# Scale stores waited for at another place, and text denominators of the last two attention groups summed on TensorE

### Which function is being tuned?

```python
IMG, TXT = 768, 256                       # image tokens first, then text tokens
img_img = (i < IMG) & (j < IMG) & (i // 256 == j // 256)     # three blocks of 256
txt_img = (i >= IMG) & (j < IMG)
txt_txt = (i >= IMG) & (j >= IMG) & (i >= j)
scores  = where(mask, q @ k.T * scale, -inf)
x = x + softmax(scores) @ v @ Wo + bo     # q from layernorm(x); k, v from ctx
w_q = clip(round(w / s), -128, 127) * s   # s = max|row of w| / 127, for w_gate, w_up, w_down
x = x + fq(silu(xq @ w_gate_q.T) * (xq @ w_up_q.T)) @ w_down_q.T
```

### Which lines change?

The scale tile and its semaphore are made in the outermost scope, so that they outlive the projection block. The wait for the three scale stores moves from the end of the projection block to the load of the scales in the output stage. In attention groups 14 and 15 (`FOLDED = NGRP - 2`) GpSimd adds tiles in pairs and cuts tiles 6 and 7, and no longer adds text halves. There TensorE multiplies the ones by the text half of each pair and by tiles 6 and 7.

```diff
-        FA, FS, FI = s.sb("row_max", [P, FJ + 1]), s.sb("row_scale", [P, NCH, FJ + 1]), s.sb("row_inverse", [P, FJ + 1])
+        FA, FS, FI = s.sb("row_max", [P, FJ + 1]), K.fs, s.sb("row_inverse", [P, FJ + 1])
...
-                    sp.dma_start(gu_scales[u]..., FS[0:FP, u::2, 0:FJ]).then_inc(fsc, 16)
-                sp.dma_start(d_scales..., FS[0:DP, :, FJ]).then_inc(fsc, 16)
+                    sp.dma_start(gu_scales[u]..., FS[0:FP, u::2, 0:FJ]).then_inc(K.fsc, 16)
+                sp.dma_start(d_scales..., FS[0:DP, :, FJ]).then_inc(K.fsc, 16)
             sp.wait_ge(fst, 32 * (NCH + 1))
-            sp.wait_ge(fsc, 48)
...
+        FOLDED = NGRP - 2
...
-                if c == 1 and i:
+                if c == 1 and 0 < i <= FOLDED:
                     pool.wait_ge(tden, i)
                 pool.tensor_tensor(PP[u % 2][:], PR[2 * c % 4][:], PR[(2 * c + 1) % 4][:], ALU.add).then_inc(paired, 1)
                 pool.wait_ge(paired, u + 1)
-                if c:
+                if c and i < FOLDED:
                     text = PP[u % 2][:, :, SIT:]
                     pool.tensor_tensor(text, text, PP[1 - u % 2][:, :, SIT:], ALU.add).then_inc(folded, 1)
...
-                pool.wait_ge(cutd, 2 * i + n + 1)
-                pool.tensor_tensor(text, text, probs, ALU.add).then_inc(folded, 1)
-                pool.wait_ge(folded, FOLDS * i + 3 + n)
+                if i < FOLDED:
+                    pool.wait_ge(cutd, 2 * i + n + 1)
+                    pool.tensor_tensor(text, text, probs, ALU.add).then_inc(folded, 1)
+                    pool.wait_ge(folded, FOLDS * i + 3 + n)
...
-                    else:
+                    elif was_i < FOLDED:
                         act.wait_ge(folded, FOLDS * was_i + 3 + was_kt - IMG // P)
...
-                        act.wait_ge(tden, i + 1)
+                        if i < FOLDED:
+                            act.wait_ge(tden, i + 1)
+                        else:
+                            act.wait_ge(pvdone, NKT * (i + 1))
                         out_copy(3, TB, tfree, i)
...
+                if i >= FOLDED and not wi:
+                    op = denominators(TB, p, slice(0, wt))
                 op.then_inc(pvdone, 1)
...
+                w = cols.stop - cols.start
-                    op = pe.matmul(bank[j * DH:(j + 1) * DH, 256:512], K.ones[:], sums[:, j, cols], start=False, stop=True,
+                    op = pe.matmul(bank[j * DH:(j + 1) * DH, 512 - w:512], K.ones[:], sums[:, j, cols], start=False, stop=True,
...
                         pe.wait_ge(paired, 3 * i + kt // 2 + 1)
+                        if i >= FOLDED:
+                            denominators(TB, PP[(3 * i + kt // 2) % 2], slice(SIT, 512))
                         denominators(IB, PP[(3 * i + kt // 2) % 2], slice(0, SIT)).then_inc(iden, 1)
-                    if kt == NKT - 1:
+                    if kt == NKT - 1 and i < FOLDED:
                         pe.wait_ge(folded, FOLDS * (i + 1))
                         denominators(TB, PP[(3 * i + 2) % 2], slice(SIT, 512)).then_inc(tden, 1)
...
                 if n == 5:
+                    sp.wait_ge(K.fsc, 48)
                     with nc.allow_non_contiguous_dma(reason="1408 scales of rows, twice"):
...
+        K.fs, K.fsc = s.sb("ffn_row_scale", [P, NCH, FJ + 1]), s.sem("ffn_scales_stored")
```

More of the change, by code:

```diff
@@ L118, in project @@
                                                              "row_inverse_done"))
-        frnd, fgu, fq, fst, fsc = (s.sem(n) for n in ("ffn_rounded", "gate_up_quantised", "ffn_quantised", "ffn_stored", "ffn_scales_stored"))
+        frnd, fgu, fq, fst = (s.sem(n) for n in ("ffn_rounded", "gate_up_quantised", "ffn_quantised", "ffn_stored"))
         blk = s.block()
@@ L205, in _ @@
                 for u in range(2):
-                    sp.dma_start(gu_scales[u].rearrange("(b p j) -> p b j", p=FP, j=FJ), FS[0:FP, u::2, 0:FJ]).then_inc(fsc, 16)
-                sp.dma_start(d_scales.rearrange("(s p) -> p s", p=DP), FS[0:DP, :, FJ]).then_inc(fsc, 16)
+                    sp.dma_start(gu_scales[u].rearrange("(b p j) -> p b j", p=FP, j=FJ), FS[0:FP, u::2, 0:FJ]).then_inc(K.fsc, 16)
+                sp.dma_start(d_scales.rearrange("(s p) -> p s", p=DP), FS[0:DP, :, FJ]).then_inc(K.fsc, 16)
             sp.wait_ge(fst, 32 * (NCH + 1))
-            sp.wait_ge(fsc, 48)
         @blk.gpsimd
```

### What did one profiled run look like?

The page is one execution under the profiler, slowest core; times in us unless marked ns, Lnnn a source line. Parts: engine busy times, 40 slices in busy tenths (PEclk is TensorE's granted clock), DMA queues, the critical chain, the costliest instruction groups (busy, mean ns, idle before and its releaser), DMA issues. The chain is left out here.

```text
span 1205.8 us, 18169 instructions
## 1 busy us (share of the span) xinstructions
PE 1067.0 (88%) x6495; PEld 704.8 (58%) x6518; DVE 759.2 (63%) x1312; ACT 518.7 (43%) x885; POOL 650.1 (54%) x355
## 2 busy tenths in 40 slices
PE   5999999999159999999999998409999499999798
PEld 4888888888136566666666664206666244444343
DVE  5666555664058757777777771024998577777785
ACT  3322222322104657776676667221220355654553
POOL 2443445532524979999999999713444212200273
PEclk9999999999657989999999999758999699999899
DMA  5978767766497968886888600283999534200776
GB/s 209 313 256 261 219 225 260 265 187 208 126 210 166 233 146 182 180 190 147 183 182 191 148 23 29 69 259 92 278 278 255 142 131 166 70 1 1 286 255 210
DMA packets 128748, 218.02 MB, mean 181 GB/s; under 512 B 29223, under 2 KB 54567, under 8 KB 127464
## 3 DMA queue, kind: packets, MB, share of 16 engines
q1 hardware_dynamic: 128680, 217.12, 63.9%
HBM read 134.76 MB, written 77.74 MB: 176 GB/s over the span
## 5 line engine op out<-in xcount | busy, mean ns | idle before, releaser
L619 ACT ACTIVATE a_probs<-a_st 128x512 f32<-128x512 f32 (+2 forms) x512 | 233.6, 535 | 127.3 <-PE a_st L734 95.9
L580 POOL TENSOR_TENSOR a_prob_sums<-a_probs 128x2048 f32<-128x2048 f32 x48 | 220.0, 4584 | 51.7 <-ACT a_probs L619 42.5
L659 DVE TENSOR_REDUCE a_max<-a_work 128x2 f32<-128x512 f32 x192 | 123.2, 684 | 58.0 <-PE a_work L705 57.8
L734 PE MATMUL a_st<-a_q_stack,a_k_stack 97*128 97x512 f32 x384 | 147.8, 428 | 8.1 <-DMA a_q_stack<-a_max_rows 4.2
L705 PE MATMUL a_work<-a_k_stack,a_q_stack 96*128 96x256 f32 x384 | 85.8, 318 | 37.1 <-DMA a_q_stack<-q_split 37.1
L710 PE MATMUL a_work<-a_k_stack,a_q_stack 96*128 96x512 f32 (+1 forms) x256 | 115.3, 464 | 0.0
L656 DVE CUSTOM_DVE_ANT_0 a_masked_scores<-a_work,kept_mask 128x384 f32<-128x384 f32 (+1 forms) x128 | 79.5, 621 | 53.1 <-PE a_work L710 53.0
L705 PEld LDWEIGHTS a_work<-a_k_stack,a_q_stack 96*128 96x128 f32 x384 | 70.4, 206 | 58.8 <-DMA a_q_stack<-q_split 37.8
L659 DVE TENSOR_REDUCE a_max_parts<-a_work 128x1 f32<-128x512 f32 x128 | 88.0, 688 | 24.9 <-PE a_work L710 21.0
L1301 POOL TENSOR_TENSOR d_out<-d_out,kept_ffn_x 128x512 f32<-128x512 f32 x28 | 42.6, 1547 | 97.7 <-DVE d_out L1328 97.7
L224 POOL TENSOR_SCALAR p_x<-p_x,p_neg_mean,p_rstd 128x512 f32<-128x512 f32 x32 | 28.1, 889 | 123.3 <-DVE p_rstd L329 123.3
(11 more groups left out here) (172 smaller groups left out, 2275.1 us busy)
## 6 DMA issues: line engine op xcount, KB each, us to landing
a_k_stack<-k_split SPq DMA_DIRECT2D x48, 512.0 KB, 8.1
a_q_stack<-q_split SPq DMA_DIRECT2D x48, 512.0 KB, 14.1
kept_ffn_x<-x_scratch SPq DMA_DIRECT2D x14, 1024.0 KB, 7.9
p_c<-in_ctx_dram SPq DMA_DIRECT2D x8, 1024.0 KB, 8.7
p_x<-in_x_dram SPq DMA_DIRECT2D x8, 1024.0 KB, 10.9
v_scratch<-p_v_stage SPq DMA_DIRECT2D x16, 512.0 KB, 9.0
k_split<-p_stage_hi SPq DMA_DIRECT2D x16, 512.0 KB, 4.1
k_split<-p_stage_lo SPq DMA_DIRECT2D x16, 512.0 KB, 5.0
```

Of the source, the lines that this page charges most:

```text
L580: pool.tensor_tensor(PP[u % 2][:], PR[2 * c % 4][:], PR[(2 * c + 1) % 4][:], ALU.add).then_inc(paired, 1)
L619: act.activation(PR[kt % 4][:, j, 0:w], STB[:, n % NST, 0:w], ACT.Exp, scale=SCALE).then_inc(edone, 1)
L659: dve.tensor_reduce(out, src, AX.X, ALU.max).then_inc(wfree, 1)
L734: op = pe.matmul(out.rearrange("p (c t) -> p c t", t=SIT), keys, q, start=True, stop=True)
```

### How long did it take before?

| | before |
|---|---|
| time, median of 3 | 1208.06 us (1207.03 to 1208.68) |
| profiled execution: time, span | 1207.62 us, 1205.8 us |
| TensorE busy | 1067.0 us, 88% of the span |
| VectorE busy | 759.2 us, 63% |
| GpSimd busy | 650.1 us, 54% |
| ScalarE busy | 518.7 us, 43% |
| GpSimd, adding tiles in pairs (L580) | 220.0 us, 48 of 4584 ns |
| GpSimd, adding text halves (L584) | 76.2 us, 32 of 2380 ns |
| ScalarE, exponentials (L619) | 233.6 us, idle 127.3 us before them |

### What happened to the run time?

Faster: a run takes 1.1% less time than it did.

The changed kernel took 1195.26 us (median of 4 runs, 1194.54 to 1197.51) beside 1207.8 us for the kernel before (median of 4, one run more than in the section on the time before): a ratio of 0.9892, 95% interval 0.987 to 0.9914. The profiled execution has a span of 1194.0 us where it had 1205.8 us, so 11.8 us can be looked for in the two traces.

The account below looks back on a forecast made before the run. It took SyncE's scale-store wait to bound the projections' end and GpSimd to bound attention's end. Terms: 1208.1 - 9 - 7 = 1192, added passes net zero; predicted 1192.3 us, range 1189 to 1198.

Parts of the forecast that it names:

- The end of attention: Last groups of attention: without GpSimd's text additions the last text bank copy comes near 768 us, not 775.19: minus 7 us.
- The added TensorE passes further up: Groups 14 and 15: about six more passes, plus 2.4 us, against ScalarE's shorter waits for GpSimd, minus 2: net zero.
- The passage from projections to attention: Projections' end: scale-store wait moved away, stack loads and first matmul start about 9.4 us earlier: minus 9 us.
- The way to a slower kernel: Load completions queue behind scale stores, GpSimd's pair additions still set attention's end, only added passes count: 1210.5 us; slower: 0.01.
- The milder form of it: Passage into attention: only part of the slower case holds, half of the 9.4 us is lost: 1197 us, called likelier.

### Why was the prediction right, and which term was too large?

The main cause of the outcome, 1207.8 to 1195.26 us, is two waits taken off the path. In the traces 6.6 us of the 11.8 us come from the end of attention, where GpSimd's additions of text halves held back the last copy, and 5.4 us from the passage into attention, where every engine waited for three small stores (8.1 us earlier at the first load, 2.7 us given back by slower loads). Together they are 0.2 us more than the whole; small differences elsewhere make that up. With the denominators changed alone the kernel took 1204.07 us beside 1209.98 us for the kernel before, with the wait moved alone 1204.36 us: 5.9 and 5.6 us, which add up to the whole within their intervals.

**The end of attention (forecast minus 7): right.** The reading was that GpSimd's additions of text halves hold back the last copy of the text bank. It stood 9.96 us behind TensorE's last full tile of values and stands 2.86 us behind it now, 7.1 us less; group 15 fell from 24.40 to 17.43 us, and to the same 17.43 us with this part of the change alone.

**The added TensorE passes further up (forecast net zero): right to 0.5 us.** Group 14 grew from 23.01 to 23.39 us, and the stretch of group 15 up to that last full tile from 14.44 to 14.57 us. The step set six more passes (plus 2.4 us) against waits for GpSimd that go away (minus 2 us). Only the balance was measured; no run has the one without the other.

**The passage from projections to attention (forecast minus 9, measured minus 5.4): right in kind, too large.** This is the mis-sized term. The step read: the loads start about 9.4 us earlier "on idle DMA engines, and the first matmul with them". Both halves of it were too large.

The start came only 8.1 us earlier, because the block's end now waits 1.3 us for the large weight store ahead of the scale stores; in two more executions with the stores left in flight it waited 1.9 and 2.0 us. That large store was itself held up: the first stack load was issued 4.7 us after it in the two kernels that issue the scale stores later, and 5.4 to 6.3 us after it in the three executions with the scale stores right behind it.

And the idle engines did not give their ordinary rate. With the scale stores not yet landed, the stack loads moved 1.04 MB instead of 1.51 MB in their first 8 us, the first of them landed 8.4 instead of 5.1 us after its issue, the first matmul came 20.5 instead of 17.6 us after the first issue, and 2.7 us were given back. With the scale stores issued in the middle of attention and the loads starting 0.75 us earlier still, it was 1.50 MB, 5.1 us and 17.7 us again, which shows that the stores in flight slow the loads, not the early start. From the first stack issue to the copy of the second group's text bank, where the steady beat of the groups begins, it took 109.8 to 110.2 us in the four kernels without such stores in flight, and 111.7 to 112.6 us in the three executions with them.

**The way to a slower kernel** (later completions queue behind the scale stores, and nothing is won) was half true. Completions do queue: with the scale stores in another engine's queue just ahead of a large store, the wait for that large store grew from 3.5 to 9.6 us. And in the changed kernel the first stack load landed at 327.0 us, 10.1 us after the last scale store's issue, about when that store itself would land by the kernel before (9.4 and 10.4 us in two executions). But the first matmul waits for the last of the first stacks, some 18 us after the first issue and so after that moment. What reached it was by these rows the slower rate, which the estimate of 2.3 us for the missing 0.47 MB nearly covers; the two effects were not separated by a run.

The milder form of it, half of the 9.4 us lost and 1197 us, is what came closest: 4.0 us of them were lost. That the time lies in the range of 1189 to 1198 us owes something to the session as well. In a later one the changed kernel took 1199.24 us, beside 1210.66 us for the kernel before. The gain was 12.5 us at first and 11.4 us then, where 16 were forecast.

What stays open is why the rate falls: these runs show that it does while the small stores' landing is pending and their packets are no longer moving, but not where in the path of a transfer.

### What carries over to other kernels?

An idle resource beside a wait is not proof that the wait's full length can be had: ask what is still pending on it, and size the overlap by the first thing that will share it. Here tiny scattered stores cost 9.4 us when waited for alone. Left in flight at the seam they cost 3.4 us against the run that issued them in the middle of attention (0.7 us of a later start and 2.7 us of slower loads), and in the middle of attention they made one group 3.7 us longer: moving them on gained nothing.

Where one helper engine's sums trail the last tile of a stage, move them to the engine that is idle there, for the last rounds alone: two groups of sixteen gave 6.6 us. TensorE's price is by estimate 3.1 us of work (seven passes of 0.44 us more than before in the two groups; its busy figure, in which some records are missing, rose by 2.1 us), and little of it showed in the time.

### What did the runs show of the hardware?

- Three stores of 5.5, 5.5 and 2.0 KB in pieces of 16 and 4 bytes kept their issuer waiting 9.4 us (10.4 us in another execution) after the last issue, though the DMA engines had moved the bytes within about 1.5 us of it. The Trainium skill ("DMA: Bandwidth & Descriptors", section "Latency and other measured facts") gives HBM an access latency of up to 2 us at high load; this landing was several times that, with the engines idle.
- Loads issued behind these stores before they would have landed moved 0.95 to 1.04 MB in their first 8 us (three executions), where they moved 1.46 to 1.51 MB in the five other kernels, and the first of them landed after 8.4 to 8.6 us instead of 5.1 to 6.8.
- A store's completion was held up by small stores issued on another engine's queue: 9.6 us instead of 3.5 us.
- Issuing the same three stores took SyncE 2.8 us at the end of the projections, 5.5 us in the steady beat of attention (526.74 to 532.20 us; one group was 3.7 us longer in that run), and 13.6 us right behind the issues of seven loads.
